# A two-layer recurrent block on 8 cores: GpSimd forms two of the exact sweeps' products, and four f32 buffers move to PSUM or go

**Profiler page.** The page is one execution under the profiler, slowest core; times in us unless marked ns, Lnnn a source line. Parts: engine busy times, 40 slices in busy tenths (PEclk is TensorE's granted clock), DMA queues, the critical chain, the costliest instruction groups (busy, mean ns, idle before and its releaser), DMA issues.

```text
span 126.1 us, 3611 instructions; the slowest of 8 cores (124.9 to 126.1 us)
## 1 busy us (share of the span) xinstructions
PE 110.1 (87%) x1121; PEld 83.4 (66%) x1121; DVE 114.7 (91%) x481; ACT 101.5 (80%) x436; POOL 8.7 (7%) x35
## 2 busy tenths in 40 slices
PE   5679999998778877999978888888999999999992
PEld 1259889797344334799656454546866799987981
DVE  2699999999999999998449999999999999999883
ACT  4277999988889899685367999999999999976630
POOL 7500200000000000004330000000000000000000
PEclk9999999999999999999999999999999999999999
DMA  2717333333330000000000000000000000000001
GB/s 46 159 70 249 86 87 87 83 88 88 86 83 1 0 0 5 3 0 5 0 3 0 0 0 8 0 0 3 5 0 3 0 0 5 0 3 0 8 0 29
DMA packets 4102, 4.08 MB, mean 32 GB/s; under 512 B 232, under 2 KB 3696, under 8 KB 4080
## 3 DMA queue, kind: packets, MB, share of 16 engines
q1 hardware_dynamic: 3936, 3.74, 10.3%
q10 hardware_dynamic: 144, 0.08, 0.6%
HBM read 3.76 MB, written 0.07 MB: 30 GB/s over the span
## 4 chain that ended last, share of the span: by engine, by line
DVE 36%; PE 32%; ACT 14%; issue 11%; DMA 4%; DVEq 1%; SPq 0%
PE ps L1027 31%; DVE g_new L856 6%; DVE g_rough L868 5%; DVE l_c L686 4%; DVE l_d L671 4%; DMA wx_x<-in_wx_x 4%; DVE l_ig L664 3%; ACT l_ifo L486 3%; DVE l_h L659 3%; DVE g_rh L847 2%; ACT l_tc L484 2%; ACT g_cand L522 2%; ACT g_rz L534 2%; ACT g_rz L536 2%; ACT g_rz L537 2%
## 5 line engine op out<-in xcount | busy, mean ns | idle before, releaser
L486 ACT ACTIVATE l_ifo<-ps 128x384 f32<-128x384 f32 (+1 forms) x52 | 25.0, 481 | 0.0
L479 ACT ACTIVATE l_g<-ps 128x128 f32<-128x128 f32 (+1 forms) x52 | 14.4, 277 | 6.2 <-PE ps L1027 3.8
L686 DVE TENSOR_TENSOR_SCAN l_c<-l_ifo,l_c,l_ig 128x128 f32<-128x128 f32 (+1 forms) x39 | 18.5, 474 | 0.2
L522 ACT ACTIVATE g_cand<-ps 128x128 f16<-128x128 f32 (+1 forms) x56 | 16.7, 298 | 0.7 <-PE ps L1027 0.5
L534 ACT ACTIVATE g_rz<-ps 128x128 f16<-128x128 f32 (+1 forms) x56 | 15.9, 284 | 1.5 <-PE ps L1027 1.1
L1027 PE MATMUL ps<-warm_rhs 128*128 128x384 bf16 (+1 forms) x59 | 15.7, 362 | 1.5 <-POOL warm_rhs L408 1.5
L484 ACT ACTIVATE l_tc<-l_c 128x128 f32<-128x128 f32 (+1 forms) x52 | 15.9, 306 | 0.6 <-DVE l_c L686 0.2
L536 ACT ACTIVATE g_rz<-ps 128x128 f16<-128x128 f32 (+1 forms) x56 | 15.7, 280 | 0.0
L856 DVE TENSOR_TENSOR g_new<-g_rz,g_cand 128x128 f16<-128x128 f16 (+1 forms) x60 | 14.3, 238 | 0.1
L1027 PEld LDWEIGHTS ps<-l_d,wh_lead 128*128 128x128 f16 x96 | 5.4, 97 | 13.2 <-DVE l_d L671 13.2
L1027 PE MATMUL ps<-g_rough,gu_lead 128*128 128x128 f16 x64 | 11.1, 223 | 3.0 <-DVE g_rough L868 0.5
(11 more groups left out here) (189 smaller groups left out, 306.8 us busy)
## 6 DMA issues: line engine op xcount, KB each, us to landing
w<-in_W SPq DMA_DIRECT2D x8, 256.0 KB
rest<-in_rest SPq DMA_DIRECT2D x1, 768.0 KB, 5.2
wx_x<-in_wx_x SPq DMA_DIRECT2D x1, 320.0 KB, 4.2
wh<-in_Wh SPq DMA_DIRECT2D x1, 256.0 KB, 2.7
wx_x<-in_wx_x SPq DMA_DIRECT2D x1, 192.0 KB, 5.1
small<-in_small ACTq DMA_DIRECT2D x1, 80.0 KB, 3.9
out<-sums SPq DMA_DIRECT2D x1, 64.0 KB, 1.6
b<-in_b SPq DMA_DIRECT2D x1, 4.0 KB
```

The source lines that it names most:

```text
L479: act.activation(cell[:, j, :], l_pre(j, 3), ACT.Tanh).then_inc(l_g_ready, 1)
L486: act.activation(ifo[:, j, :, :].rearrange("p g t -> p (g t)"), l_pre(j, 0, 3), ACT.Sigmoid).then_inc(l_ifo_ready, 1)
L522: act.activation(cand[:, i, :], g_pre(i, 2), ACT.Tanh).then_inc(g_cand_ready, 1)
L686: dve.tensor_tensor_scan(l_c[:, j * CH:(j + 1) * CH], ifo[:, j, 1, :], ig[:, j, :], l_c[:, j * CH - 1:j * CH] if j else 0.0, ALU.mult, ALU ...
```

**Old kernel.**

| what | value |
|---|---|
| time before, median of 3 | 128.28 us (127.96 to 128.83) |
| profiled execution, its own time | 127.84 us |
| its span (slowest core; cores 124.9 to 126.1) | 126.1 us |
| PE, DVE, ACT, POOL busy | 110.1, 114.7, 101.5, 8.7 us |
| window 28 to 48 us (exact LSTM sweeps), busy of 20 us | PE 16.23, DVE 19.90, ACT 17.62, POOL 0 |
| window 84 to 110 us (exact GRU sweeps), busy of 26 us | PE 24.58, DVE 25.92, ACT 25.59, POOL 0 |
| granted TensorE clock | 1.00 in every window |

**Reference program.**

```python
def lstm_step(carry, xz_t):                 # xz = x @ Wx + b
    prev_h, prev_c = carry
    ai, af, ao, ag = split(xz_t + prev_h @ Wh, 4)
    next_c = sigmoid(af) * prev_c + sigmoid(ai) * tanh(ag)
    next_h = sigmoid(ao) * tanh(next_c)

def gru_step(h, xs):                        # x + attention(lstm) is xs's source
    z = sigmoid(xzt + h @ U_z + vz)
    r = sigmoid(xrt + h @ U_r + vr)
    hh = tanh(xht + (r * h) @ U + vh)
    h_new = (1.0 - z) * h + z * hh

out = x2 + experts(gru(x2))                 # x2 = x + layer_norm(band_attention(lstm(x)))
```

**Patch.** In the exact sweeps GpSimd forms the LSTM state (`l_h`), but for the last two steps, and the GRU's reset state (`g_rh`). The LSTM's sigmoid over three gates is issued as two, the input gate alone and then forget and output gate together; ScalarE's tanh of the cell comes first in an iteration. The GRU's update gate is not formed in exact sweeps: the share is (keep - 1) * candidate, and the scan subtracts it. The LSTM's tanh and input share and the GRU's candidate and share lie in PSUM. Since the scan of step s overwrites a state that the reset product of step s+1 reads, VectorE waits for GpSimd's product ahead of it. The filling matmuls are three of 256 columns where they were two of 384.

```diff
+        def g_share(j):
+            return ps[:, G_BANK + j, CH:2 * CH]
+        def l_input(j):
+            return ps[:, G_BANK + (j + NCH - 1) % NCH, CH:2 * CH]
...
+        def on_pool(s, n, k, rough):
+            return k >= rough and not (rough and s >= n - LAG)
...
 # GpSimd, LSTM and GRU
+                    if on_pool(s, n, k, rough):
+                        pool.wait_ge(l_tc_ready, s + 1)
+                        pool.tensor_tensor(l_h[:, j * CH + 1:(j + 1) * CH + 1], l_ifo[:, j, 2, :], l_tc[:, j, :],
+                                           ALU.mult).then_inc(l_exact_h_ready, 1)
...
+                    if k >= max(1, rough):
+                        states = g_rough[(k - 1) % 3] if rough and k == rough else g_h
+                        pool.wait_ge(g_r_ready, nth(s, k0, 1))
+                        pool.tensor_tensor(g_rh[k % 2][:, j, :], g_r[:, j, :], states[:, j * CH:(j + 1) * CH],
+                                           ALU.mult).then_inc(g_exact_rh_ready, 1)
...
 # ScalarE, LSTM
-                    if s < n:
-                        act.wait_ge(l_pre_ready, s + 1)
-                        act.activation(cell[:, j, :], l_pre(j, 3), ACT.Tanh).then_inc(l_g_ready, 1)
+                    if s >= LAG and k >= rough:
+                        cell_tanh()
                     if s < n:
+                        act.wait_ge(l_pre_ready, s + 1)
+                        act.activation(cell, l_pre(j, 3), ACT.Tanh).then_inc(l_g_ready, 1)
+                    if s >= LAG and k < rough:
+                        cell_tanh()
+                    if s < n and k < rough:
                         act.activation(ifo[:, j, :, :].rearrange("p g t -> p (g t)"), l_pre(j, 0, 3),
+                                       ACT.Sigmoid).then_inc(l_ifo_ready, 1)
+                    elif s < n:
+                        act.activation(ifo[:, j, 0, :], l_pre(j, 0), ACT.Sigmoid).then_inc(l_i_ready, 1)
+                        act.activation(ifo[:, j, 1:3, :].rearrange("p g t -> p (g t)"), l_pre(j, 1, 2),
                                        ACT.Sigmoid).then_inc(l_ifo_ready, 1)
...
 # ScalarE, GRU
-                        act.activation(rz[:, j, 1, :], g_pre(j, 1), ACT.Sigmoid).then_inc(g_z_ready, 1)
+                        if k < rough:
+                            act.activation(g_rz16[:, j, 1, :], g_pre(j, 1), ACT.Sigmoid).then_inc(g_z_ready, 1)
                         act.activation(keep[:, j, :], g_pre(j, 1), ACT.Sigmoid, scale=-1.0).then_inc(g_keep_ready, 1)
...
 # VectorE, GRU
+                        kept(dve, s)
+                        dve.wait_ge(g_cand_ready, s + 1)
+                        dve.scalar_tensor_tensor(out=g_share(j), in0=g_keep[:, j, :], scalar=1.0, in1=g_share(j),
+                                                 op0=ALU.subtract, op1=ALU.mult).then_inc(g_new_ready, 1)
...
+                    if k and s + 1 < n and k0 + (s + 1) // NCH > rough:
+                        reset_done(dve, s + 1, k0, rough)
...
-                                           h[:, j * CH:j * CH + 1] if j else 0.0, ALU.mult, ALU.add).then_inc(g_h_ready, 1)
+                                           h[:, j * CH:j * CH + 1] if j else 0.0, ALU.mult,
+                                           ALU.add if k < rough else ALU.subtract).then_inc(g_h_ready, 1)
...
-                    if s < n and k0 + s // NCH:
+                    if s < n and 0 < k0 + s // NCH < rough:
                         reset_state(s)
...
 # TensorE, LSTM (FILL is 3 where it was 2)
                         for _ in range(FILL if rough else 0):
-                            ins = mm(ps[:, G_BANK + j, CH:512], warm_rhs[:, 0:128], warm_rhs[:, CH:512])
+                            ins = mm(ps[:, G_BANK + j, 2 * CH:512], warm_rhs[:, 0:128], warm_rhs[:, 2 * CH:512])
```

More of the change, by code:

```diff
@@ L44 @@
 LAG = 2
-FILL = 2
+FILL = 3
 WIDE = CH + SPAN
@@ L143, in recurrent_kernel @@
         l_ifo = sb("l_ifo", [128, NCH, 3, CH])
-        l_g = sb("l_g", [128, NCH, CH])
-        l_ig = sb("l_ig", [128, NCH, CH])
         l_c = sb("l_c", [128, T])
@@ L151, in recurrent_kernel @@
         g_all_d = sb("g_all_d", [128, NCH, CH], F16)
-        g_rz = sb("g_rz", [128, NCH, 2, CH])
+        g_r = sb("g_r", [128, NCH, CH])
         g_keep = sb("g_keep", [128, NCH, CH])
         g_rh = [sb(f"g_rh{p}", [128, NCH, CH]) for p in range(2)]
-        g_cand = sb("g_cand", [128, NCH, CH])
-        g_new = sb("g_new", [128, NCH, CH])
         qkv_chunks = sb("qkv_chunks", [128, NCH, 3, CH])
@@ L279, in recurrent_kernel @@
         l_h_ready, l_d_ready, l_guess_ready = sweep_sem("l_h_ready"), sweep_sem("l_d_ready"), sweep_sem("l_guess_ready")
+        l_exact_h_ready, l_i_ready = sweep_sem("l_exact_h_ready"), sweep_sem("l_i_ready")
         g_r_pre, g_z_pre, g_keep_ready = sweep_sem("g_r_pre"), sweep_sem("g_z_pre"), sweep_sem("g_keep_ready")
@@ L282, in recurrent_kernel @@
         g_rh_ready, g_cand_pre, g_cand_ready = sweep_sem("g_rh_ready"), sweep_sem("g_cand_pre"), sweep_sem("g_cand_ready")
+        g_exact_rh_ready = sweep_sem("g_exact_rh_ready")
         g_new_ready, g_h_ready, g_d_ready = sweep_sem("g_new_ready"), sweep_sem("g_h_ready"), sweep_sem("g_d_ready")
@@ L304, in kept, with reset_done @@
             eng.wait_ge(g_keep_ready, s + 1)
+        def on_pool(s, n, k, rough):
+            return k >= rough and not (rough and s >= n - LAG)
+        def reset_done(eng, s, k0, rough):
+            if k0 + s // NCH < max(1, rough):
+                eng.wait_ge(g_rh_ready, nth(s, k0, 1))
+            else:
+                eng.wait_ge(g_exact_rh_ready, nth(s, k0, max(1, rough)))
         def nth(s, k0, first):
@@ L444, in _, with lstm @@
             pool.wait_ge(x_in, 16)
+            def lstm(k0, n, rough=0):
+                for s in range(n):
+                    k, j = k0 + s // NCH, s % NCH
+                    if on_pool(s, n, k, rough):
+                        pool.wait_ge(l_tc_ready, s + 1)
+                        pool.tensor_tensor(l_h[:, j * CH + 1:(j + 1) * CH + 1], l_ifo[:, j, 2, :], l_tc[:, j, :],
+                                           ALU.mult).then_inc(l_exact_h_ready, 1)
+            lstm(0, LSTM_SWEEPS * NCH, LSTM_ROUGH)
             pool.wait_ge(l_c_ready, LSTM_SWEEPS * NCH)
@@ L455, in _, with gru @@
             inv_deviation()
+            def gru(k0, n, rough=0):
+                for s in range(n):
+                    k, j = k0 + s // NCH, s % NCH
+                    if k >= max(1, rough):
[3 more added lines that the diff above has]
+                                           ALU.mult).then_inc(g_exact_rh_ready, 1)
+            gru(0, GRU_SWEEPS * NCH, GRU_ROUGH)
             def stages():
                 barrier(pool, 1)
-                full_sweeps(pool, lambda k, n: None, L_PEELED, lambda side: barrier(pool, side))
+                full_sweeps(pool, lstm, L_PEELED, lambda side: barrier(pool, side))
                 barrier(pool, 0)
@@ L462, in stages @@
                 barrier(pool, 1)
-                full_sweeps(pool, lambda k, n: None, G_PEELED, lambda side: barrier(pool, side))
+                full_sweeps(pool, gru, G_PEELED, lambda side: barrier(pool, side))
             general_path(pool, stages)
@@ L475, in lstm, with cell_tanh @@
                         beside[s]()
-                    ifo, cell = (l_ifo16, l_g16) if k < rough else (l_ifo, l_g)
-                    if s < n:
-                        act.wait_ge(l_pre_ready, s + 1)
-                        act.activation(cell[:, j, :], l_pre(j, 3), ACT.Tanh).then_inc(l_g_ready, 1)
-                    if s >= LAG:
+                    ifo, cell = (l_ifo16, l_g16[:, j, :]) if k < rough else (l_ifo, l_input(j))
+                    def cell_tanh():
                         before, i = k0 + (s - LAG) // NCH, (s - LAG) % NCH
@@ L519, in gru @@
                         k, i = k0 + (s - 2) // NCH, (s - 2) % NCH
-                        cand = g_cand16 if k < rough else g_cand
+                        cand = g_cand16[:, i, :] if k < rough else g_share(i)
                         act.wait_ge(g_cand_pre, nth(s - 2, k0, 1))
-                        act.activation(cand[:, i, :], g_pre(i, 2), ACT.Tanh).then_inc(g_cand_ready, 1)
+                        act.activation(cand, g_pre(i, 2), ACT.Tanh).then_inc(g_cand_ready, 1)
                     if s < n and k0 + s // NCH == 0:
-                        rz, keep, cand = (g_rz16, g_keep16, g_cand16) if rough else (g_rz, g_keep, g_cand)
+                        keep, cand = (g_keep16, g_cand16[:, s, :]) if rough else (g_keep, g_share(s))
                         act.wait_ge(g_z_pre, s + 1)
-                        act.activation(rz[:, s, 1, :], g_pre(s, 1), ACT.Sigmoid).then_inc(g_z_ready, 1)
+                        if rough:
+                            act.activation(g_rz16[:, s, 1, :], g_pre(s, 1), ACT.Sigmoid).then_inc(g_z_ready, 1)
                         act.activation(keep[:, s, :], g_pre(s, 1), ACT.Sigmoid, scale=-1.0).then_inc(g_keep_ready, 1)
```

(77 more changed lines are left out.)

**Predicted.** VectorE was taken to bound the exact LSTM and GRU sweeps. Savings of 3.3 us (LSTM) and 3.6 us (GRU), less 1.1 us, gave 5.8 us off 128.3: 122.5 us, range 119.5 to 127.0.

**Outcome.** Faster: a run takes 3.3% less time than it did.

| | before | after |
|---|---|---|
| time, median | 128.12 us (126.98 to 128.83, 4 runs) | 123.42 us (123.2 to 123.66, 4 runs) |
| ratio after to before | | 0.967, 95% interval 0.962 to 0.973 |
| span of the profiled core | 126.1 us | 121.9 us |
| busy PE, DVE, ACT, POOL | 110.1, 114.7, 101.5, 8.7 us | 109.5, 109.0, 98.2, 33.5 us |

The account below looks back on a forecast made before the run.

Parts of the forecast that it names:

- VectorE bounds the exact sweeps at 0.98 us a step: Exact LSTM and GRU sweeps: VectorE busy 19.90 of 20 and 25.92 of 26 us, 0.98 us a step from scan to scan.
- ScalarE takes over at 0.86: Exact LSTM steps: with one more activation ScalarE needs some 0.85 us a step and becomes the limit, taken as 0.86.
- scan, tanh, state on GpSimd and change filling two steps in 1.63 us: Exact LSTM: this chain must fit into two steps, 1.63 us with GpSimd's product at 0.45 us.
- The price of GpSimd's 128x128 f32 product: Estimated at 0.45 us, between a cast at 0.29 and a one-input 128x128 operation at 0.72 us; no row gave it.
- 28 x 0.12 = 3.3 us: Exact LSTM steps: the saving forecast for the LSTM, 0.12 us in each of 28 steps.
- 28 x 0.13 = 3.6 us: Exact GRU steps: the saving forecast for the GRU, 0.13 us in each of 28 steps.
- VectorE's own work (0.78 us): Exact sweeps: one product per step taken off VectorE lowers its own work to about 0.78 us a step.
- a loop over four steps (0.85): Exact GRU: loop through reset, GpSimd, matmul, candidate, share and scan, about 3.4 us over four steps, 0.85 a step.
- Contention: Exact sweeps: little slowing of VectorE beside GpSimd expected, as shares in PSUM leave remaining operations one SBUF input; earlier 0.58 against 0.26 us.
- for starts, ends and stalls: Whole kernel: 1.1 us subtracted from the LSTM and GRU savings, leaving 5.8 us.

**Why the prediction was right in sum and wrong in the GRU.**

**The main cause.** The kernel is faster because GpSimd, idle before, took one of four operations per exact LSTM step off VectorE: a step of a regular sweep fell from 0.96 to 0.83 us, and 24 steps took 3.25 us less. That is most of the 3.7 us that the stretches behind the start lost (4.7 us, 3.3%, in the times first measured, 3.75 us in a repeat). With only the LSTM state put back on VectorE, 2.9 us of these returned (126.1 us in all, step 0.955 us). With only the split of the LSTM's sigmoid undone the kernel took 125.4 us and the step 0.90 us: ScalarE then does less, but the input share waits for the whole sigmoid. So the offload needs the split. The LSTM part alone gave 3.2 us, the GRU part alone 0.9 us.

**What bounds the LSTM.** It was forecast that VectorE bounds the exact sweeps at 0.98 us a step, and that in the LSTM ScalarE takes over at 0.86, with scan, tanh, state on GpSimd and change filling two steps in 1.63 us. Right: ScalarE runs without a gap at 0.83 us, and the chain is 1.66 us for two steps. The price of GpSimd's 128x128 f32 product, bounded between 0.29 and 0.72 us and taken as 0.45, is 0.46 us. The LSTM's term, "28 x 0.12 = 3.3 us" (the product is 3.4), measured 3.25 over 24 steps; the last sweep, with attention and norm behind it, gained nothing (14.36 us against 14.26).

**The step that failed** is the GRU's: "28 x 0.13 = 3.6 us", from a step of 0.85 us. It measured 0.8 us. The forecast weighed VectorE's own work (0.78 us) and a loop over four steps (0.85), and didn't weigh TensorE's own work. Yet TensorE was busy 24.58 of 26 us in the exact GRU sweeps before, about 0.92 us of each step of 0.98 (an estimate from these two numbers), and the change takes none of it away. What the traces show, by groups of steps from scan to scan:

| exact GRU steps | before, us | after, us | forecast difference | measured |
|---|---|---|---|---|
| 1 to 4 | 4.02 | 3.60 | -0.5 | -0.4 |
| 5 to 8, with the copy of the own state | 4.04 | 4.07 | -0.5 | 0.0 |
| 9 to 20, mostly beside expert matmuls | 11.56 | 10.92 | -1.6 | -0.6 |
| 21 to 27, with the sums of all changes | 7.27 | 7.52 | -0.9 | +0.3 |

- **TensorE.** In twelve steps TensorE also has an f32 matmul for the experts to do. There it issues its matmuls without an idle stretch and needs 0.91 us from one step's first matmul to the next step's (a round), in ten of the twelve and on all eight cores. VectorE's candidate share starts 0.10 us after ScalarE's candidate has ended: VectorE waits for it. In the kernel before that distance was 0.19 us in the median, and the candidate lay ready. With TensorE's matmul of the old reset share left out (0.27 us a step) the round stayed at 0.91 us, since the expert matmul then waits for the reset gate: it starts 0.05 to 0.06 us after the gate's end, 0.13 in the kernel after. With half of GpSimd's product it stayed at 0.91 as well. No run moved or left out the expert matmuls, so that they set these steps is read from the traces. In the steps without them the share also starts 0.10 us behind the candidate in most; there the loop from the change through TensorE's queue and the candidate back to the next change but one takes about 0.89 us a step.
- **One more wait on VectorE.** The scan may not overwrite a state before GpSimd has read it, and the wait for that stands in front of the scan. From change to scan it is 0.20 us in the two exact steps that lack the wait, 0.23 in the first step of a sweep and 0.29 to 0.31 in the others, though the product waited for was done long before: the scan at 89.18 us waits for one that ended at 88.57. This is the same in all eight kernels with the GRU's part of the change and on all their cores (median 0.294 us of 120 scans in each), with half of GpSimd's product and in steps of 1.1 us too. The trace records two waiting instructions of VectorE between change and scan in those steps, one in a sweep's first step, none in the two that lack the wait. So a product of 0.20 us went and up to 0.10 us of waiting came. It raised VectorE's own work from the 0.78 us forecast to about 0.84, an estimate from the steps in which it didn't wait for a candidate (0.87 us, and 0.81 in a sweep's last). That is still less than TensorE's 0.91, so it explains little of the missing time; no run took this wait away alone.
- **Contention.** Little was expected, because the exact sweeps' remaining VectorE operations read one input from SBUF. Two kinds were overlooked: the copy of the own state, and the sum of all changes in the sweep before the last. Where GpSimd's product ran beside them, they took 0.38 and up to 0.58 us, 0.23 and 0.29 in the kernel before. TensorE then waited for the late one:

```profile
108.28 0.45 POOL L490 TENSOR_TENSOR g_rh<-g_r,g_h 128x128 f32<-128x128 f32 x1 [0.57 <-ACT g_r L583]
108.30 0.58 DVE L957 TENSOR_TENSOR g_all_d<-g_h,g_rough 128x128 f16<-128x128 f32 x1
...
108.94 0.23 PE L1101 MATMUL ps<-g_all_d,gu_left 128*128 128x128 f16 x1 [0.26 <-DVE g_all_d L957]
```

These are rows of the timeline of the kernel after. GpSimd's product starts 0.02 us ahead, and VectorE's operation ends only 0.15 us after it. The Trainium skill, GPSIMD Engine Reference, section Specifications, says that GpSimd shares its SBUF interfaces with VectorE and contends with its instructions that have two SBUF inputs or run in a two-port mode. The trace agrees for the first kind, by these 0.58 us. With half of GpSimd's product 0.4 us came back, in the three steps where the two ran side by side. With the old share's matmul left out as well the exact GRU was 1.15 us shorter than in the kernel after, 0.9 of it in the steps 21 to 27: there the product and the matmul did count.

The 1.1 us taken off "for starts, ends and stalls" covered part of the miss, and about 1 us of the 4.7 us measured comes from starts and spread, so that 122.5 us stood against 123.4. The forecast held because it had a reserve and some luck, not because its GRU was right: 5.8 us were forecast, and the stretches that the change acts on lost 3.7.

**What stays open:** 0.27 us more in the rough GRU sweeps, which the change doesn't touch. One step of 1.05 us there, 0.69 elsewhere, makes it up, with VectorE waiting for a gate of ScalarE. It is the same step on all eight cores. Every kernel with the LSTM state on GpSimd has one such step (1.04 to 1.06 us); with that state on VectorE the longest step of this part is 0.89 us, and with the GRU part alone 0.87. So it comes with the LSTM's part of the change; why, no run shows.

**What to carry to other kernels.**

Before you forecast a step for a relieved engine, divide every other engine's busy time in that stretch by its steps: here TensorE's 24.58 of 26 us left little room for 0.85 us. Count the waits that an offload adds to the queue that it relieves: a hand-over back to the busy engine took up to half of the 0.20 us that it saved, even where it never had to wait. Give an idle engine an operation, and then look at the chain across two or three pipeline steps for who needs its input sooner; here the gain came only with the sigmoid split so that the input share could start. And list every operation of the busy engine beside the offloaded one, also those that come once a sweep, with what they read from SBUF.

**What the runs showed of the hardware.**

- GpSimd took 0.46 us for a 128x128 f32 product with two SBUF inputs, 0.32 us for 128x64: 0.14 us for 64 columns, and by an estimate from these two about 0.18 us that don't depend on them. VectorE took 0.26 us for the 128x128 product. The Trainium skill, GPSIMD Engine Reference, section Performance versus the Vector engine, has 1.96 times for 2048 columns; here, at 128, it is 1.8 times.
- One more semaphore wait ahead of a VectorE scan moved its start from 0.20 to 0.29 us behind the operation before it, though the semaphore had long been set; ahead of a sweep's first scan, which has one wait less, it was 0.23 us.
- In a collision on SBUF it can be either engine that waits: at 109.62 us GpSimd's product took 0.55 us beside a VectorE operation that had started 0.05 us before it and took its usual 0.28.
